# A two-layer gated cross-attention and mixture-of-experts kernel: rows dispatched to the experts in two parts

## The diff under test

The rows are dispatched in two parts, groups 0 to 4 and groups 5 to 7, each with its own buffer region, unit table and pad rows. The first part gets 17 units (10 + 7), the second 13 (6 + 7); all 30 are always run, the first part's ahead. Stage A scatters groups 0 to 4 only (40 transfers), builds the first part's table after group 4 is placed, and leaves the routing of group 7 to stage B. In stage B GpSimd issues the 24 scatters of groups 5 to 7 between units 2 and 13 (two a unit), VectorE routes group 7 and builds the second table, and from unit 22 GpSimd gathers the results of groups 0 and 1 (two transfers a unit). The first group's keys, results, LayerNorm and queries of stage C are also prepared beside late units. All weights are now loaded and split in stage A, in 16 pieces of 504 columns rather than 8 of 560; the second layer's weights had been split beside the units (L1226). The clearing of stage C's value buffer goes from VectorE to GpSimd. The core of the diff:

```diff
-NUNIT = NB * P * K // UNIT + E - 1
-REGION = NB * P + P
+PARTS = ((0, 5), (5, 8))
+UNITS_OF = tuple((g1 - g0) * K + E - 1 for g0, g1 in PARTS)
+FIRST_OF = (0, UNITS_OF[0])
+NUNIT = sum(UNITS_OF)
+UMAX = max(UNITS_OF)
+REGION = 5 * GT + P
...
-WPIECE = WCOL["w12"][1] // NG
-DPIECE = (NW - WCOL["sel1"][0]) // NG
-assert WPIECE * NG == WCOL["w12"][1] and DPIECE * NG == NW - WCOL["sel1"][0] and WCOL["wg0"][1] <= WPIECE
-
-
-CONST = dict(tri=P, expert_of=E, row_in=1, steps=E, upto=E * E, base=E, half=E, half_last=E, experts=E,
-             units=NUNIT, rows=NUNIT)
...
+        def stage_of(i):
+            k = i % 4
+            if k < 2:
+                return stage[:, k, :]
+            return xn_last[:].rearrange("p g t d -> p (g t d)")[:, (k - 2) * WPIECE:(k - 1) * WPIECE]
...
-                for i in (2 * g, 2 * g + 1):
-                    if i >= NG:
-                        break
-                    if i >= 2:
-                        sp.wait_ge(s_split, i - 1)
-                    sp.dma_start(stage[:, i % 2, :], weights[:, i * WPIECE:(i + 1) * WPIECE]).then_inc(s_dma[i % 2], 16)
+                for i in range(4 * g, min(4 * g + 4, NPIECE)):
+                    if i >= 4:
+                        sp.wait_ge(s_split, i - 3)
...
+        def part_of(g):
+            return int(g >= PARTS[1][0])
+
+        def scatter(q, tile):
+            g, t = tile // TG, tile % TG
+            if t == 0:
+                q.wait_ge(r_rows, g + 1)
+            for k in range(K):
+                q.indirect_dma_start(
+                    out=x_units, out_offset=bass.IndirectOffsetOnAxis(ap=x_rows[:, k, tile:tile + 1], axis=0),
+                    in_=xn_of_group(g)[:, t, :].bitcast(I32), in_offset=None).then_inc(s_scattered[part_of(g)], 16)
+
+        def scatter_pad(q, h):
+            q.wait_ge(r_tables, PAD[h])
+            q.indirect_dma_start(out=x_units, out_offset=bass.IndirectOffsetOnAxis(ap=pad_rows[0:32, h:h + 1], axis=0),
+                                 in_=pad_zero[:].bitcast(I32), in_offset=None).then_inc(s_scattered[h], 16)
...
+                    for i in range(4 * a.c, min(4 * a.c + 4, NPIECE)):
+                        pool_split(q, i)
+                if w and w.c < 4:
+                    for tile in range(TG * w.c, TG * w.c + TG):
+                        scatter(q, tile)
+                if w and w.c in (4, 5):
+                    for tile in range(4 * TG + 2 * (w.c - 4), 4 * TG + 2 * (w.c - 3)):
+                        scatter(q, tile)
+            unrolled(step, 5, 3)
+            scatter_pad(q, 0)
...
+                if u and u.c < NG - 1:
                     v.wait_ge(lg0.lg_copied, u.c + 1)
-                    choose(*routed_with(u))
-            unrolled(step, 5, 4)
-            unit_table()
-            token_rows()
+                    choose(v, u.c, 0)
+                    choose(v, u.c, 1)
+                if w and w.c == 4:
+                    for part in range(4):
+                        unit_table(v, 0, part)
+            unrolled(step, 5, 3)
...
+                if u == 18:
+                    c_prepare["spread_keys"](sp)
+                if u == 20:
+                    c_prepare["place_keys"](sp)
+            c_prepare["queries"](sp)
...
+            def stored(n):
+                for i in range(2):
+                    q.wait_ge(b_stored[i], 16 * ((n + 1 - i) // 2))
+
+            q.wait_ge(r_tables, UNITS[0])
+            q.wait_ge(s_split, NPIECE)
             weights_of(0)
             weights_of(1)
-            q.wait_ge(r_tables, LATER)
-            q.wait_ge(s_scattered, 16 * (2 * NB + 1))
+            q.wait_ge(s_scattered[0], 16 * (2 * TG * PARTS[0][1] + 1))
+            q.wait_ge(a_s_ready, NG)
+            q.wait_ge(a_res, NG)
             for u in range(3):
                 rows(u)
             for u in range(2, NUNIT):
+                if u + 1 == FIRST_OF[1]:
+                    q.wait_ge(r_tables, UNITS[1])
+                    q.wait_ge(s_scattered[1], 16 * (2 * TG * (PARTS[1][1] - PARTS[1][0]) + 1))
                 if u + 1 < NUNIT:
                     rows(u + 1)
                 weights_of(u)
-                if u == 5:
+                if u < 14:
+                    scatter(q, TG * PARTS[1][0] + u - 2)
+                if u == 14:
+                    scatter_pad(q, 1)
+                if u == 18:
+                    q.wait_ge(r_tables, LATER)
                     c_prepare["pool"](q)
-                if u % 2 == 0 and 4 <= u < 4 + 2 * NG:
-                    i = u // 2 - 2
-                    cols = slice(DW0 + i * DPIECE, DW0 + (i + 1) * DPIECE)
-                    q.wait_ge(s_split_hi, NG + i + 1)
-                    q.tensor_tensor(w_lo[:, cols], stage_d[:, i % 2, :], w_hi[:, cols].bitcast(F32),
-                                    ALU.subtract).then_inc(s_split, 1)
+                if u == 22:
+                    stored(FIRST_OF[1])
+                if 22 <= u < 26:
+                    gather(q, 0, u - 22)
+                if 26 <= u < 30:
+                    gather(q, 1, u - 26)
+                if u == 28:
+                    ln2.pool_rstd(q, Group(None, 0))
+                    ln2.pool_norm(q, Group(None, 0))
...
+                if c == 1:
+                    prefix(pe, NG - 1)
+                if c == 17:
+                    pe.wait_ge(b_xl, c + 2)
+                    c_prepare["pe"](pe, 0)
+                if c == 28:
+                    pe.wait_ge(b_xl, c + 2)
+                    ln2.pe_transpose(pe, Group(None, 0), XT)
+                if c == 30:
+                    pe.wait_ge(ln2.lo_done, 1)
+                    c_prepare["pe"](pe, 1)
...
+                if c == 9:
+                    a_.wait_ge(r_tables, DIFF)
+                    a_.activation(re_[:], re_[:], ACT.Exp, bias=zero_col[:, 0:1]).then_inc(r_exp, 1)
+                if c == 17:
+                    c_prepare["act"](a_, 0)
+                if c == 28:
+                    ln2.act_high(a_, Group(None, 0), XT)
...
+                if c in (0, 1):
+                    choose(v, NG - 1, c)
+                if c == 2:
+                    place(v, NG - 1)
+                if 3 <= c < 7:
+                    unit_table(v, 1, c - 3)
+                if c in (7, 8):
+                    token_rows(v, c - 7)
+                if c == 10:
+                    token_shares(v)
+                if c == 17:
+                    v.wait_ge(r_tables, BIAS[1])
+                    c_prepare["dve"](v, 0)
+                if c == 25:
+                    add_first(v)
+                if c == 26:
+                    ln2.dve_stats(v, Group(None, 0))
+                if c == 28:
+                    ln2.dve_low(v, Group(None, 0), XT)
+                if c == 30:
+                    c_prepare["dve"](v, 1)
...
-            first = Group(None, 0)
-            prepare(first, 0)
-            prepare_values(first)
-            turn_next(first)
-            pe.wait_ge(ln2.lo_done, 1)
-            prepare(first, 1)
+            prepare_values(Group(None, 0))
             unrolled(step, 4, 2, ahead=1)
...
+            clear_values()
+            add_results(Group(None, 1))
...
+                    if n.c > 1:
+                        add_results(n)
                     ln2.pool_rstd(q_, n)
                     ln2.pool_norm(q_, n)
                     if n.c + 1 < NG:
-                        gather(n.c + 1)
+                        if n.c == 1:
+                            for i in range(2):
+                                q_.wait_ge(b_stored[i], 16 * ((NUNIT + 1 - i) // 2))
+                        for t_ in range(TG):
+                            gather(q_, n.c + 1, t_)
```

More of the change, by code:

```diff
@@ L149 @@
     NW += _w
-WPIECE = WCOL["w12"][1] // NG
-DPIECE = (NW - WCOL["sel1"][0]) // NG
-assert WPIECE * NG == WCOL["w12"][1] and DPIECE * NG == NW - WCOL["sel1"][0] and WCOL["wg0"][1] <= WPIECE
-CONST = dict(tri=P, expert_of=E, row_in=1, steps=E, upto=E * E, base=E, half=E, half_last=E, experts=E,
-             units=NUNIT, rows=NUNIT)
+NPIECE = 2 * NG
+WPIECE = WCOL["wd"][1] // NPIECE
+assert WPIECE * NPIECE == WCOL["wd"][1] and WCOL["wg0"][1] <= WPIECE
+CONST = dict(tri=P, expert_of=E, row_in=1, steps=E, upto=E * E, base=2 * E, half=2 * E, half_last=2 * E, experts=E,
+             units=UMAX, rows=UMAX)
 CCOL, NCONST = {}, 0
@@ L255, in flamingo_kernel @@
         s_small = sem("small_weights_loaded")
-        s_dma = [sem("weights_staged0"), sem("weights_staged1")]
+        s_dma = [sem(f"weights_staged{i}") for i in range(4)]
         s_split_hi = sem("weights_high_done")
@@ L526, in flamingo_kernel @@
-        base_now = sb("base_now", [P, E])
-        spread_at = sb("spread_at", [P, 2 * TG, E])
-        tb = {n: sb(f"tb_{n}", [P, E]) for n in ("cnt", "units", "until", "from", "first", "last", "delta")}
+        at_ = sb("at_", [P, K, TG, E])
+        base_now = sb("base_now", [P, 2, E])
+        spread_at = sb("spread_at", [P, TG, E])
```

(188 more changed lines are left out.)

409 lines of the change are left out of this document (141 added, 268 removed).

## What the kernel has to compute

```python
x = x + tanh(g_xattn[0]) * L0_xattn(layernorm(x), ctx)   # one head, softmax over 77 keys
x = x + tanh(g_ffn[0])   * L0_ffn(layernorm(x))          # 8 experts of 256 hidden, top 2 by softmax
x = x + tanh(g_xattn[1]) * L1_xattn(layernorm(x), ctx)   # 16 heads of 8
x = x + tanh(g_ffn[1])   * L1_ffn(layernorm(x))          # 8 experts of 96 hidden, top 2 by sigmoid, and a shared one

# L0_ffn
probs = softmax(x @ Wg); vals, idx = top_k(probs, 2); vals /= vals.sum()
y[row] = sum over its two experts e of vals[e] * (relu(x[row] @ W1[e] + b1[e]) @ W2[e] + b2[e])
```

## The kernel as it stood

| | before |
|---|---|
| time, median of 3 runs | 691.87 us (690.09 to 692.24) |
| profiled execution | 690.83 us, span 689.0 us |
| mean granted TensorE clock over the span | 0.852 of full speed |
| PE / DVE / ACT / POOL busy | 528.7 / 494.7 / 339.1 / 327.8 us |
| chain that ended last, by engine | PE 50%, DVE 18%, POOL 15%, issue 7%, DMA 5%, ACT 3% |

### One profiled run, no edit

The page is one execution under the profiler, slowest core; times in us unless marked ns, Lnnn a source line. Parts: engine busy times, 40 slices in busy tenths (PEclk is TensorE's granted clock), DMA queues, the critical chain, the costliest instruction groups (busy, mean ns, idle before and its releaser), DMA issues.

```text
span 689.0 us, 11173 instructions
## 1 busy us (share of the span) xinstructions
PE 528.7 (77%) x3666; PEld 413.6 (60%) x3666; DVE 494.7 (72%) x1295; ACT 339.1 (49%) x558; POOL 327.8 (48%) x330
## 2 busy tenths in 40 slices
PE   4867666404889993107899999999985899999996
PEld 3656454203677772005676777777764677888884
DVE  2977778561878994304778888888787679988885
ACT  3322321102867770003677777777663465555552
POOL 3436677776788833486767877842202100000000
PEclk9556865555999997556899999999998899999998
DMA  5401111113245532133342542451300000000001
GB/s 171 122 26 55 57 49 47 49 53 116 67 150 160 165 114 94 48 88 108 87 118 73 138 136 70 124 132 37 91 2 1 0 2 16 16 17 15 15 16 30
DMA packets 34296, 49.56 MB, mean 72 GB/s; under 512 B 6257, under 2 KB 21634, under 8 KB 34242
## 3 DMA queue, kind: packets, MB, share of 16 engines
q1 hardware_dynamic: 28274, 34.44, 17.1%
q0 software_dynamic: 5968, 14.44, 7.2%
HBM read 29.77 MB, written 19.09 MB: 71 GB/s over the span
## 4 chain that ended last, share of the span: by engine, by line
PE 50%; DVE 18%; POOL 15%; issue 7%; DMA 5%; ACT 3%; POOLq 1%; SPq 0%; DVEq 0%; ACTq 0%
PE psum L431 7%; PE psum L433 7%; PE psum L432 7%; POOL x_by_expert L602 5%; PE psum L1517 5%; DMA b_x<-x_by_expert,unit_rows 3%; PE psum L1532 3%; DVE c_mx L1684 3%; DVE c_sm L1690 2%; PE psum L1905 2%; PE psum L1507 2%; POOL xh L1821 2%; POOL rstd L348 2%; PE psum L677 2%; PE psum L658 2%
## 5 line engine op out<-in xcount | busy, mean ns | idle before, releaser
L1627 ACT ACTIVATE c_pt<-psum 77x512 f32<-77x512 f32 x128 | 74.6, 585 | 45.8 <-PE psum L1517 45.3
L1517 PE MATMUL psum<-ident,c_pf 128*77 128x128 f32 x512 | 76.6, 285 | 0.3 <-ACT c_pt L1627 0.3
L431 PE MATMUL psum<-xh,w_all 128*128 128x512 f32 (+1 forms) x168 | 71.5, 426 | 1.4 <-DVE xl L392 1.4
L602 POOL DMA_INDIRECT x_by_expert<-xn_all,x_rows x64 | 62.4, 975 | 18.9 <-issue 18.9
L1632 ACT ACTIVATE c_pf<-c_sm,zero_col,exp_scale 128x616 f32<-128x616 f32 x64 | 57.4, 897 | 22.4 <-DVE c_sm L1690 22.0
L1517 PEld LDWEIGHTS psum<-ident,c_pf 128*77 128x77 f32 x512 | 59.3, 151 | 14.7 <-issue 9.4
L433 PE MATMUL psum<-xh,w_all 128*128 128x512 f32 (+1 forms) x168 | 67.7, 403 | 0.0
L432 PE MATMUL psum<-xl,w_all 128*128 128x512 f32 (+1 forms) x168 | 67.6, 402 | 0.0
L347 POOL TENSOR_SCALAR vpe<-mv 128x4 f32<-128x4 f32 x32 | 7.5, 234 | 124.6 <-DVE mv L339 66.2
L1684 DVE TENSOR_REDUCE c_mx<-psum 128x8 f32<-128x616 f32 x64 | 50.7, 792 | 16.2 <-PE psum L1508 15.6
L1690 DVE TENSOR_TENSOR c_sm<-psum,c_mx 128x616 f32<-128x616 f32 x64 | 51.2, 800 | 6.5
(11 more groups left out here) (257 smaller groups left out, 1409.3 us busy)
## 6 DMA issues: line engine op xcount, KB each, us to landing
w_all<-c_q_spread SPq DMA_DIRECT2D x24, 256.0 KB
y_by_unit<-b_yo SPq DMA_DIRECT2D x23, 256.0 KB, 3.1
c_q_spread<-w_all SPq DMA_DIRECT2D x8, 512.0 KB, 3.6
ctxg<-in_ctxT SPq DMA_DIRECT2D x16, 156.0 KB, 3.1
c_k_spread<-w_all SPq DMA_DIRECT2D x8, 312.0 KB, 2.2
stage<-in_weights SPq DMA_DIRECT2D x8, 280.0 KB, 3.0
x_all<-in_x SPq DMA_DIRECT2D x8, 256.0 KB, 2.9
out_dram<-x_all SPq DMA_DIRECT2D x8, 256.0 KB, 2.3
```

The costliest lines, as they stand in the source:

```text
L431: pe.matmul(o, wh, h, start=start, stop=False)
L602: q.indirect_dma_start(out=x_units, out_offset=bass.IndirectOffsetOnAxis(ap=x_rows[:, k, t:t + 1], axis=0), in_=xn_all[:, g, t % TG, :].bi ...
L1517: ins = pe.transpose(bank[2 + q % 2][0:S2, j * P:(j + 1) * P], pf1[:, h % 2, (q % 2) * HQ + j, :], ident[:])
L1627: a_.activation(pt[:, q % NC4, :], bank[2 + q % 2][0:S2, :], ACT.Copy).then_inc(pt_done, 1)
```

## Timing with the edit

Change in run time: +1.9%.

| | before | after |
|---|---|---|
| time, median of 3 runs | 691.87 us | 704.12 us (703.79 to 705.08) |
| ratio to before, 95% interval | | 1.0187 [1.0156, 1.0218]: slower, by 1.9% |
| profiled execution, span | 689.0 us | 702.0 us |
| mean granted TensorE clock | 0.852 | 0.897 |
| PE / DVE / ACT / POOL busy | 528.7 / 494.7 / 339.1 / 327.8 us | 556.8 / 523.3 / 358.7 / 350.1 us |

What follows compares the result with a forecast made beforehand. The prediction took three successive stretches to set the time: stage A, the units and stage C's prologue. Their changes, -19, +52 and -27 us, summed to +6 us, giving 698 us, with a range of 676 to 716.

Steps and rivals of the forecast that it cites:

- Stage A: Start up to the first unit: VectorE's routing ends it instead of GpSimd's scatters, first unit near 143 us, gain 19 us.
- The prologue: Stage C, last store to the norm releasing the first scores: GpSimd's remaining work 17 us in place of 43, gain about 27.
- The units: First unit to last store: 30 units take 154 us where 23 took 102, a loss of 52 us.
- twenty units at 5 to 6 us: Units 2 to 13 and 22 to 29, each with two more indirect transfers on GpSimd: about 112 us.
- ten near 3.8: The ten units without added indirect transfers beside them: about 38 us together.
- a few more: Added to the units' time for the norm and gathers that units wait on, within the 154 us.
- The way to the other side: Units: GpSimd runs ahead, transfers fit beside TensorE, 30 units near 4.3 us, 129 us, total 673; faster by over 0.3%: 0.34.
- The sum: Whole kernel: stage A, prologue and units, -19 - 27 + 52 = +6 us, so 698 us, slower.

## Afterwards

### Why the prediction had the direction and half the size

**The main cause of the measured outcome.** The two parts need 30 units where one needed 23, because each part pays for seven units that only some routings need. Seven added units in the old kernel, with nothing else changed, cost 26.1 us (717.39 against 691.27 us). In the profile the earlier start gained 14.1 us and the shorter prologue 30.1, together 44 us; the seven units take 26 of them. Work put beside the other units took 11.1 us more in the first 13 intervals between units' results than in the old kernel, and 19.6 us more in the last 16 than in the old kernel with 30 units; 1.5 us went at the start: 58 us in all. By this account the gains would have outweighed the rest without the seven units, by an estimated 12 us; no run took them out of the new kernel.

**The prologue: right, a little better than forecast.** The prediction put a gain of 27 us on having the first results, norm and queries ready by the last store (its own figures, 17 in place of 43, make 26). The way from VectorE's copy of the last unit's result to the first scores fell from 46.1 to 16.0 us. With the same work put back behind the units it took 51.7 us and the kernel 722.74 us, so the gain is of that work.

**Stage A: mis-sized, 14 us for 19.** The prediction summed VectorE's work up to the last group and put the first unit near 143 us; it came at 148.5. It had no term for what GpSimd does behind VectorE. The first part's table takes 6.8 us (124.06 to 130.87), about as expected, but it stands ahead of the last group's statistics, and GpSimd waits for those with four scatters, the pad and two weight copies still behind the wait. GpSimd's timeline of the kernel after, the wait in brackets, and the load of the first unit's rows:

```profile
135.07 0.23 POOL L351 TENSOR_SCALAR vpe<-mv 128x4 f32<-128x4 f32 x1 [10.50 <-DVE mv L330]
...
144.94 1.01 POOL L1218 DMA_INDIRECT b_x<-x_by_expert,unit_rows  x1 [0.16 <-issue]
```

GpSimd stood idle for 10.5 us and then needed ten more, and the rows took 3.4 us more to land; the sum by engine had no place for one engine's queue waiting on the other's. No run moved the table alone, so this rests on the trace. Nor is all of the 5 us explained: in the kernel without the scatters beside the units, and in the one with the gathers put behind them, stage A was left alone and GpSimd waited 10.5 us again, yet the first unit came at 144.2 and 146.2 us. So the miss lay between 1 and 5 us.

**The units: the largest error, 58 us for 52.** The forecast was 154 us: twenty units at 5 to 6 us paced by GpSimd's transfers, ten near 3.8, and "a few more", 4 us, for the norm and gathers that units wait on. From the first turn to the last store it was 160.4 us. The step that failed most in size is the first unit, which the sum counted at one pace of 3.8 us: from its first turn to the copy of its result it took 18.5 us, and with the last store it stands for 19 us. In the old kernel that way took 16.9 us, and it is part of the 102 us that the forecast was compared with. The other 29 units were forecast too slow: by the prediction's own rates the first 13 intervals between copies come to 71 us and the last 16, with the 4 us, to 79; they took 65.8 and 75.5. So 15 us too little and 9 too much left an error of 6, and that the sum came this close is partly luck.

The pace of the early units was as forecast (the first five copies 5.6 us apart), but the cause was only half there. Without the scatters the first 13 intervals fell by 6.7 us, with VectorE's routing and tables moved ahead of the units by 3.9, with both by 17.2: VectorE was as full as GpSimd, busy for 27.1 of the 28 us from the first copy on (GpSimd for 23.8, besides its issue), and the prediction had not counted its added work in the units at all. In the late units the waits were larger than the 4 us put on them: TensorE waits in order for the norm, and VectorE in order for what follows from it. The timelines of TensorE and of VectorE, kernel after:

```profile
291.58 0.91 PE L383 MATMUL psum<-ident,xn 128*128 128x128 f32 x4 [3.15 <-POOL xn L371]
```

```profile
296.72 0.69 DVE L396 TENSOR_TENSOR xl<-psum,xh 128x512 fp32r<-128x512 f32 x1 [7.50 <-ACT xh L390]
```

One copy comes 10.6 us after the one before it, where plain units are 3.7 us apart, a loss of 6.9 us; where the keys are prepared another takes 7.2 us, 3.5 more than a plain unit, which no run took apart. With the gathers, norm and queries taken away from the late units these fell by 14.4 us, from 75.5 to 61.1. Less the norm's 6.9 us that leaves an estimated 7.5 us for the eight units with gathers, about half of what 5.6 us a unit in place of 3.8 had put on them.

**The way to the other side** was that GpSimd would run ahead and units cost 4.3 us each. It did not: counted in the same way, from the first turn to the last store, the 30 units took 160.4 us, 5.3 each. Even with routing and scatters out of the way they took 144.4 us, 4.8 each.

**The sum.** -19 - 27 + 52 made +6; measured in the profile up to the first scores, with the first unit's turn and the last store as borders, -14 - 30 + 58 made +14, and the time rose by 12.25 us. The signs and the order of the terms were right, and that the change would cost time was. Stage A and the units erred to the same side by 5 and 6 us, and the prologue's 3 us gave only part of it back.

### What to carry to other kernels

When work is split into parts that each must be padded for the worst case, price the padding first: here it was 3.7 us for each of seven more units, more than the earlier start brought. A loop's time is compared like with like: the first unit's way from its start to its result, 18.5 us here, belongs in both sums or in neither. Work put beside a loop has to be counted on every engine it touches, not on the one that looks fullest, since engines at the same pace hide each other; and one step that an engine's queue takes in order (here a norm from another engine) holds up all that stands behind it, 6.9 us in one unit. Whether the norm would have been free with a unit's more lead, no run shows.

### What was unexpected of the hardware

By the traces VectorE and GpSimd also slowed each other; no run was made for this alone. VectorE's subtraction of two tensors in SBUF (128x1024) took 1.21 us at best and up to 2.67 us. VectorE's and then GpSimd's timeline of the kernel after, around one such case:

```profile
169.62 2.35 DVE L1390 TENSOR_TENSOR xl<-b_hr,xh 128x1024 fp32r<-128x1024 f32 x1
```

```profile
168.84 0.98 POOL L1218 DMA_INDIRECT b_x<-x_by_expert,unit_rows  x1 [0.30 <-issue]
169.81 1.06 POOL L1225 CAST w_all<-w_all 128x1024 fp32r x1
171.04 1.78 POOL L611 DMA_INDIRECT x_by_expert<-xn_last,x_rows  x1 [0.17 <-issue]
```

The subtraction starts within GpSimd's indirect transfer and ends 1.1 us after the copy of weights (169.81 + 1.06 = 170.87, 169.62 + 2.35 = 171.97), about its own shortest length; the scatter that starts in the meantime takes 1.78 us in place of 0.96 and ends 0.85 us after the subtraction. Of the 160 indirect transfers of this trace the 18 that took over 1.3 us all began while such a subtraction ran; the 138 that began outside one took at most 1.23 us. Even VectorE's operation of 128x40 that ends the table of result rows took 1.80 us beside GpSimd's transfers, and 0.20 us with the routing ahead of the units.

The Trainium skill, page "SBUF — State Buffer", section "Who interferes with whom", says that a VectorE instruction with two SBUF inputs contends with a GpSimd instruction that reads SBUF. It calls the shared ports an exclusive lock and lets the order of issue decide who blocks. For the copies of weights the trace agrees on the blocking, by the numbers above, and on the order only in part: a subtraction that began 0.23 us after such a copy (186.83 against 186.60 us) ended 1.1 us after it, but so did the one shown, which began 0.19 us before its copy. For descriptor generation the same section infers no stall from such an instruction; here scatters with their row numbers in SBUF were held, at 1.78 us for 0.96, and the measurement decides.
